# Three-layer graph attention on one core: logits without their mask matmul, target row by transposes

### Which function is being tuned?

```python
mask = adjacency_matrix.astype(jnp.float32) + jnp.eye(n, dtype=jnp.float32) > 0
for l in range(3):
    si = x @ attn_w[l, :d]
    sj = x @ attn_w[l, d:]
    scores = si[:, :, None] + sj[:, None, :] + attn_b[l]
    scores = jnp.where(scores >= 0, scores, 0.2 * scores)
    scores = jnp.where(mask, scores, -jnp.inf)
    attn = jax.nn.softmax(scores, axis=-1)
    agg = jnp.einsum('bij,bjd->bid', attn, x)
    h = layernorm(x + agg, g1[l], beta1[l])
    ff = gelu(h @ W1[l] + b1[l]) @ W2[l] + b2[l]
    x = layernorm(h + ff, g2[l], beta2[l])
# the last layer, _L1, once:
# the same kind of scores from Wh, softmax, the 16 largest of each row kept, aggregation, elu
```

### Which lines change?

The target row no longer comes from four matmuls of split parts per graph: two transposes of the broadcast column write it once per graph (`scores`), and the mask no longer passes through TensorE. The mask is built ahead of `residual2` of its step, with the value -9e15 where there is no edge. VectorE makes `SLOPE` times the row plus the mask (`logits`), ScalarE's relu now writes to a separate tile (`edges`, in the memory of `g_raw`), one graph after the other in turn with VectorE, and `least` subtracts the two and takes the row minimum in one instruction per tile; the exponentials take the scale -1. The first two of the four products for the target column go between the last `feed_low`s of the step. GpSimd's `gather_bias` waits for the row minimum in place of `x_lo`. The last graph-attention layer keeps its scheme.

```diff
@@ -45,6 +45,8 @@
     SLOPE = 0.2
     TOP = 16
     RING = 4
+    NO_EDGE = -9e15
+    HUGE = 3e38
     DMA = 16
     VEC = ("w_src", "w_dst", "gamma1", "beta1", "b2", "gamma2", "beta2")
     NV = len(VEC)
...
@@ -125,8 +126,7 @@
 
         top8, next8 = top_lists[:, 0], top_lists[:, 1]
 
-        neg_ident = top_lists[:, :, :, :].rearrange("p l c e -> p (l c e)").bitcast(BF16)
-
+        edges = g_raw[:, :, :].rearrange("p s (c n) -> p (s c) n", n=N)
 
         wh_hi = [gt_hi[:, 2 * i:2 * i + 2, :].rearrange("p f (c d) -> p (f c) d", d=D)
                  for i in range(2)]
...
@@ -307,7 +306,7 @@
 
                 if not (isinstance(u, int) and u == GROUPS):
                     wait_alone(sp, mask_loaded, DMA * (u - GROUPS))
-                wait_alone(sp, scores_done, u - 1)
+                wait_alone(sp, logits_done, GRAPHS * (u - 1))
                 sp.dma_start(mask[:, bass.ds(u % 2, 1), :, :].rearrange("p s c n -> p (s c n)"),
                              mask_dram[bass.ds(u % GROUPS, 1), :, :].rearrange("g p n -> (g p) n")
                              ).then_inc(mask_loaded, DMA)
@@ -481,7 +480,7 @@
             def gather_bias(l, u, follows=True):
                 wait_alone(pool, norm1_done, u + 1)
                 if follows:
-                    wait_alone(pool, x_split, u + 2)
+                    wait_alone(pool, max_done, u + 2)
                 if not (isinstance(u, int) and u < 2):
                     wait_alone(pool, res2_done, 2 * (u - 1))
                 hb = h_bias[:, bass.ds(u % 2, 1), :, :].rearrange("p s c d -> p (s c) d")
...
@@ -603,18 +605,19 @@
             def edge_scores(u):
                 act.wait_ge(scores_done, u + 1)
                 act.wait_ge(src_done, u + 1)
-                if not (isinstance(u, int) and u == 0):
-                    act.wait_ge(pt_done, u)
-                for c in range(TILES):
-                    ins = nc.scalar.activation(prob[:, c, :], s_ps[:, c, :], ACT.Relu,
-                                               bias=src_b[:, c:c + 1], scale=1.0 - SLOPE)
-                ins.then_inc(edges_done, 1)
-
-            def exps(u):
+                for b in (1, 0):
+                    if b == 0:
+                        act.wait_ge(logits_done, GRAPHS * u + 1)
+                    for c in range(b * NB, (b + 1) * NB):
+                        ins = nc.scalar.activation(edges[:, c, :], s_ps[:, b * NB, :], ACT.Relu,
+                                                   bias=src_b[:, c:c + 1], scale=1.0 - SLOPE)
+                    ins.then_inc(edges_done, 1)
+
+            def exps(u, scale=-1.0):
                 act.wait_ge(max_done, u + 1)
                 for c in range(TILES):
                     ins = nc.scalar.activation(prob[:, c, :], prob[:, c, :], ACT.Exp,
-                                               bias=neg_max[:, c:c + 1],
+                                               bias=neg_max[:, c:c + 1], scale=scale,
                                                accum_out=row_sum[:, c:c + 1])
                 ins.then_inc(exp_done, 1)
...
@@ -796,27 +799,15 @@
                                            stop=(last and n == len(pairs) - 1))
                 return ins
 
-            def scores(u, layer_0=False):
-
-                if layer_0:
-                    pe.wait_ge(mask_made, u + 1)
-                else:
-                    pe.wait_ge(mask_loaded, DMA * (u - GROUPS + 1))
-                pe.wait_ge(dst_done, u + 1)
+            def scores(u):
+
+                pe.wait_ge(target_done, u + 1)
                 for b in range(GRAPHS):
-
-                    tiles = slice(b * NB, (b + 1) * NB)
-                    nc.tensor.matmul(s_ps[:, tiles, :].rearrange("p c n -> p (c n)"), neg_diag[:, :],
-                                     mask[:, bass.ds(u % 2, 1), tiles, :].rearrange(
-                                         "p s c n -> p (s c n)"), start=True, stop=False)
                     for j in range(NB):
-                        for part in (dst_hi, dst_lo):
-                            at = b * NB + j
-                            ins = nc.tensor.matmul(
-                                s_ps[:, tiles, j * P:(j + 1) * P],
-                                part[:, at:at + 1].to_broadcast([P, P]),
-                                ident_r[:, :].unsqueeze(1).to_broadcast([P, NB, P]),
-                                start=False, stop=(part is dst_lo and j == NB - 1))
+                        at = b * NB + j
+                        ins = nc.tensor.transpose(s_ps[:, b * NB, j * P:(j + 1) * P],
+                                                  src_dst[:, 1, at:at + 1].to_broadcast([P, P]),
+                                                  ident[:, :])
                 ins.then_inc(scores_done, 1)
 
             def transpose_prob(u, ready, to=st_ps):
...
@@ -1062,21 +1050,17 @@
             def enter_mask(g, adjacency):
 
                 dve.wait_ge(adj_loaded, DMA * (g + 1))
+                for i in range(NB):
+                    own = adjacency[:, i:TILES:NB, i * P:(i + 1) * P]
+                    ins = nc.vector.tensor_tensor(
+                        own, own, ident[:, :].unsqueeze(1).to_broadcast([P, GRAPHS, P]), ALU.add)
+                ins.then_inc(own_marked, 1)
                 if not (isinstance(g, int) and g < 2):
-                    dve.wait_ge(scores_done, g - 1)
                     dve.wait_ge(mask_stored, DMA * (g - 1))
-                at = bass.ds(g % 2, 1)
+                dve.wait_ge(own_marked, g + 1)
                 nc.vector.tensor_scalar(
-                    mask[:, at, :, :].rearrange("p s c n -> p (s c) n"), adjacency,
-                    0.0, None, ALU.is_le).then_inc(edges_marked, 1)
-                dve.wait_ge(edges_marked, g + 1)
-                for i in range(NB):
-                    own = mask[:, at, i:TILES:NB, i * P:(i + 1) * P].rearrange(
-                        "p s c n -> p (s c) n")
-                    ins = nc.vector.tensor_tensor(
-                        own, adjacency[:, i:TILES:NB, i * P:(i + 1) * P],
-                        neg_ident.unsqueeze(1).to_broadcast([P, GRAPHS, P]), ALU.is_le)
-                ins.then_inc(mask_made, 1)
+                    mask[:, bass.ds(g % 2, 1), :, :].rearrange("p s c n -> p (s c) n"), adjacency,
+                    0.0, NO_EDGE, ALU.is_le, ALU.mult).then_inc(mask_made, 1)
 
             def adj_in_h_bias(g):
                 return h_bias[:, g % 2, :, :].bitcast(I32)
@@ -1088,23 +1072,14 @@
 
             products = g_raw[:, :, :].bitcast(BF16).rearrange("p s (c n) -> p c s n", c=TILES)
 
-            def node_products(rows, s, w):
-
-                for c in range(TILES):
+            def node_products(rows, s, w, c0=0, c1=TILES):
+
+                for c in range(c0, c1):
                     ins = nc.vector.scalar_tensor_tensor(
                         products[:, c, s, :], rows(c), 1.0, w, ALU.mult, ALU.mult,
                         accum_out=src_dst[:, s, c:c + 1])
                 return ins
 
-            def split_target(u, ins):
-
-                ins.then_inc(target_done, 1)
-                dve.wait_ge(target_done, u + 1)
-                nc.vector.tensor_copy(dst_hi[:, :], src_dst[:, 1, :]).then_inc(dst_hi_done, 1)
-                dve.wait_ge(dst_hi_done, u + 1)
-                nc.vector.tensor_tensor(dst_lo[:, :], src_dst[:, 1, :], dst_hi[:, :].bitcast(F32),
-                                        ALU.subtract).then_inc(dst_done, 1)
-
             def keep_source(u, ins, bias):
 
                 ins.then_inc(source_done, 1)
@@ -1115,10 +1090,12 @@
             def layer_row(l, name):
                 return vec[:, bass.ds(l, 1), VEC.index(name), :].rearrange("p l d -> p (l d)")
 
-            def target_scores(l, u, layer_0=False):
-                wait_input(dve, u, layer_0)
-                split_target(u, node_products(lambda c: tile_state(u, c), 1,
-                                              layer_row(l, "w_dst")))
+            def target_scores(l, u, layer_0=False, c0=0, c1=TILES):
+                if c0 == 0:
+                    wait_input(dve, u, layer_0)
+                ins = node_products(lambda c: tile_state(u, c), 1, layer_row(l, "w_dst"), c0, c1)
+                if c1 == TILES:
+                    ins.then_inc(target_done, 1)
 
             def source_scores(l, u):
                 keep_source(u, node_products(lambda c: tile_state(u, c), 0,
@@ -1130,11 +1107,38 @@
                 nc.vector.tensor_tensor(x_lo[:, :, :], unit_state(u), x_hi[:, :, :].bitcast(F32),
                                         ALU.subtract).then_inc(x_split, 1)
 
+            def logits(u, layer_0=False):
+                if layer_0:
+                    dve.wait_ge(mask_made, u + 1)
+                else:
+                    dve.wait_ge(mask_loaded, DMA * (u - GROUPS + 1))
+                dve.wait_ge(scores_done, u + 1)
+                if not (isinstance(u, int) and u == 0):
+                    dve.wait_ge(pt_done, u)
```

(78 more changed lines are left out.)

### Where does the old version spend its time?

One profiled execution on the slowest core, in us unless ns is written; L12 is line 12 of the kernel. 1 busy time (PEld: TensorE's weight loads), 2 busy tenths in 40 slices (PEclk: granted clock), 3 DMA queues, 4 the chain that ended last, 5 costly groups with the idle time before them and its releaser, 6 DMA issues.

```text
span 1784.9 us, 35481 instructions
## 1 busy us (share of the span) xinstructions
PE 1641.2 (92%) x11040; PEld 1516.3 (85%) x11040; DVE 1434.9 (80%) x3741; ACT 1245.7 (70%) x2457; POOL 882.5 (49%) x727
## 2 busy tenths in 40 slices
PE   3799999999999999999999999999999987777773
PEld 3799999999989999999999899999999876667763
DVE  6688888888787777777777877777777579889984
ACT  3787787878767777777776777777777556666663
POOL 2355555555454444454454544454544666555542
PEclk7899999999999999999999999999999998899996
DMA  5111010101010000000001100000000022222101
GB/s 188 61 58 59 29 59 29 59 32 39 13 31 12 6 12 6 12 12 6 12 6 54 36 12 6 12 9 8 12 6 0 25 95 72 82 94 71 59 24 36
DMA packets 54505, 64.76 MB, mean 36 GB/s; under 512 B 2624, under 2 KB 47168, under 8 KB 54336
## 3 DMA queue, kind: packets, MB, share of 16 engines
q1 hardware_dynamic: 54464, 64.25, 11.1%
HBM read 51.66 MB, written 12.58 MB: 36 GB/s over the span
## 4 chain that ended last, share of the span: by engine, by line
PE 79%; DVE 15%; issue 2%; ACT 2%; POOL 1%; DVEq 0%; DMA 0%; POOLq 0%; SPq 0%; ACTq 0%
PE y_ps L793 10%; PE y_ps L795 10%; PE y_ps L794 10%; PE z_ps L793 10%; PE z_ps L794 10%; PE z_ps L795 10%; DVE prob L1354 5%; PE s_ps L793 3%; PE s_ps L795 3%; PE s_ps L794 3%; PE s_ps L815 2%; PE s_ps L828 2%; PE z_ps L849 2%; PE z_ps L828 2%; DVE g_raw L1342 2%
## 5 line engine op out<-in xcount | busy, mean ns | idle before, releaser
L793 PE MATMUL y_ps<-w_hi,gt_hi 128*128 128x256 f32 x1536 | 439.5, 286 | 0.0
L795 PE MATMUL y_ps<-w_hi,gt_lo 128*128 128x256 f32 x1536 | 435.5, 284 | 0.0
L794 PE MATMUL y_ps<-w_lo,gt_hi 128*128 128x256 f32 x1536 | 435.5, 284 | 0.0
L649 ACT ACTIVATE z_ps<-z_ps,b_col 128x512 f32<-128x512 f32 x384 | 254.2, 662 | 144.4 <-PE z_ps L795 129.3
L1179 DVE TENSOR_TENSOR gt_lo<-z_ps,gt_hi 128x512 fp32r<-128x512 f32 x384 | 263.1, 685 | 97.9 <-ACT gt_hi L652 96.1
L793 PE MATMUL z_ps<-ht_hi,w_hi 128*128 128x512 f32 x768 | 305.1, 397 | 9.6 <-DVE ht_lo L1173 8.6
L794 PE MATMUL z_ps<-ht_lo,w_hi 128*128 128x512 f32 x768 | 300.7, 392 | 0.0
L795 PE MATMUL z_ps<-ht_hi,w_lo 128*128 128x512 f32 x768 | 299.6, 390 | 0.0
L794 PEld LDWEIGHTS y_ps<-w_lo,gt_hi 128*128 128x128 f32 x1536 | 295.6, 192 | 1.9
L793 PEld LDWEIGHTS y_ps<-w_hi,gt_hi 128*128 128x128 f32 x1536 | 295.4, 192 | 1.9
L795 PEld LDWEIGHTS y_ps<-w_hi,gt_lo 128*128 128x128 f32 x1536 | 295.4, 192 | 0.0
(11 more groups left out here) (126 smaller groups left out, 4101.3 us busy)
## 6 DMA issues: line engine op xcount, KB each, us to landing
h_bias<-in_adj SPq DMA_DIRECT2D x19, 512.0 KB, 5.2
state<-in_x SPq DMA_DIRECT2D x16, 512.0 KB, 3.6
mask<-mask_store SPq DMA_DIRECT2D x32, 256.0 KB, 2.6
w_raw<-in_x SPq DMA_DIRECT2D x16, 512.0 KB, 4.5
out_x<-state SPq DMA_DIRECT2D x16, 512.0 KB, 3.3
w_raw<-in_adj SPq DMA_DIRECT2D x13, 512.0 KB, 4.4
w_raw<-in_w SPq DMA_DIRECT2D x12, 512.0 KB, 4.1
mask_store<-mask SPq DMA_DIRECT2D x16, 256.0 KB, 4.2
```

The source lines that it names most:

```text
L649: nc.scalar.activation(z_ps[:, f % RING, :], z_ps[:, f % RING, :], ACT.Gelu, bias=b1_col[:, bass.ds(l * FB + f, 1)]).then_inc(g_done, 1)
L793: nc.tensor.matmul(out_ap, l_hi, r_hi, start=(first and n == 0), stop=False)
L794: nc.tensor.matmul(out_ap, l_hi, r_lo, start=False, stop=False)
L795: ins = nc.tensor.matmul(out_ap, l_lo, r_hi, start=False, stop=(last and n == len(pairs) - 1))
```

### How long did it take before?

| | before |
|---|---|
| median of 3 runs | 1776.37 us |
| lowest and highest | 1772.1 and 1786.55 us |
| the profiled execution: its own time, its span | 1786.66 us, 1784.9 us |
| TensorE (PE) busy | 1641.2 us, 92% |
| VectorE (DVE) busy | 1434.9 us, 80% |
| ScalarE (ACT) busy | 1245.7 us, 70% |
| GpSimd (POOL) busy | 882.5 us, 49% |
| granted TensorE clock, mean share | 0.964 |
| chain that ended last | PE 79%, DVE 15% |

### What was expected?

The prediction took TensorE to bound the steady steps; 32 us from layers two and three and 4 us from the first gave 1776 - 36 = 1740 us, 8 times in 10 between 1729 and 1755 us.

### Did it help?

The edit saved 1.5% of the run time.

| | before | after |
|---|---|---|
| median, 4 runs each | 1781.46 us | 1754.58 us |
| lowest and highest | 1772.1 and 1787.22 us | 1749.44 and 1756.29 us |
| the profiled execution: its time, its span | 1786.66, 1784.9 us | 1754.51, 1751.5 us |

The ratio is 0.9854, with a 95% interval of 0.9815 to 0.9893: 1.5% faster, where the forecast was 2.0% (1740 us against 1776). In 19 later executions the kernel before had a median of 1778.38 us.

The account below looks back on a forecast made before the run.

Parts of the forecast that it names:

- The main cause: TensorE's scores in layers two and three: four transposes at 0.44 us replace 1.41 us of matmuls; 33 x 0.97 = 32 us.
- The step that failed: First layer, 13 steps that build a mask: ht_lo 0.5 to 1 us late, so little gain, 13 x 0.3 = 4 us.
- VectorE's own stretch in front of ht_lo: On VectorE, two logits and four reductions cost about 2.7 us against 2.45 us before, but start earlier.
- the strongest way to a loss: GpSimd's bias work, some 3 us later, costs TensorE over 1 us every step: about 1790 us; slower by over 1%: 0.03.
- The moved products: Two target products fit VectorE's idle time before the last gelu splits (0.67 us before the last); the contraction should not wait.
- The last stage: End phase of the kernel: hardly changes, since the last layer keeps its scheme.

### Why was the prediction right in the later layers and wrong in the first?

The forecast was 1740 us, a gain of 36 us on 1776 us: 32 us in the two later layers, 4 us in the first. Measured was 1754.58 us, 26.9 us less than the 1781.46 us of the kernel before in the same runs (ratio 0.9854, 0.9815 to 0.9893); by the median of 19 later executions of the kernel before, 1778.38 us, the gain is 23.8 us.

**The main cause, forecast rightly.** The two transposes per graph took 0.44 us a step where the matmuls of mask and split target took 1.41 us. In layers two and three TensorE works without a gap, so each of the 28 steady steps fell by what TensorE lost, from 28.47 to 27.51 us: 27.0 us in all. From the end of the mask-building steps to the end of the three layers the time fell from 950.2 and 953.3 us, in two executions of the kernel before, to 920.6 us: 29.6 to 32.7 us against the 32 forecast. The forecast counted 33 steps at 0.97 us. What the 28 do not give comes from the steps around the two changes of layer, which took 125.9 and 129.0 us in the two executions before and 123.2 us after. That the sum comes so near is partly luck.

**The step that failed: the first layer.** The prediction said that the 13 steps there that build a mask would gain 0.3 us each, with ht_lo, the low part that TensorE's next step needs, 0.5 to 1 us late. They lost 0.61 us each, 7.9 us in all (370.2 to 378.1), with ht_lo 1.35 us late and TensorE waiting some 1.25 us a step. Against the forecast that is 11.9 us, more than the 9 us by which the gain fell short. (The other 5 us between 1740 and 1754.58 us are the kernel before, taken as 1776 us and measured as 1781.46.) Two terms were wrong.

The first is VectorE's own stretch in front of ht_lo. The prediction charged the new logits and minima 2.7 us of work against the 2.45 us of the old row maximum and said that they start earlier. The 2.7 us were right, and the earlier start holds in the later layers, where the old row maximum waited 1.59 us for ScalarE. In the first layer it waited for nothing, and the new order waits 0.49 us, since ScalarE's second pair of relus needs VectorE's logits first. Set against TensorE's scores, in one step before and one after: VectorE begins this stretch (with x_lo, the low part of the input rows) 0.95 us earlier; the mask in front adds 1.32 us, the stretch from the residual to ht_lo 0.76 us, and TensorE comes 0.97 us sooner for the result. 1.32 + 0.76 + 0.97 - 0.95 = 2.1 us, which turns 0.75 us to spare into 1.35 us late.

The second is the loop behind it, from one step's row minimum to the next. The prediction named GpSimd's later bias product as the strongest way to a loss, in every layer. It put the delay at some 3 us; set against the start of x_lo the product begins 7.1 us later than before in the first layer (319.58 behind 310.83, where it was 307.72 behind 306.10) and 4.4 us later in the others (1053.19 behind 1047.12, was 1116.95 behind 1115.32). Only in the first layer does this close a loop longer than TensorE's work: there the chain runs from the row minimum through GpSimd's bias product and roots to VectorE's norm, 319.17 to 328.27 us, and on VectorE, with 0.7 us idle, to the next minimum 20.0 us later; 9.1 + 20.0 = 29.1 us is the step. The norm waits only 0.19 us for the root, since ScalarE's exponentials and gelus, which start on the same row minimum, take nearly as long; so a faster GpSimd alone should give about 0.2 us by my estimate. That was not tried.

Two runs show that VectorE's part of this loop sets the step. With the mask work nearly left out, VectorE was spared 0.73 us and the step fell by 0.72 us, to 28.36 (one execution). With the input statistics (1.78 us) moved from in front of the minimum to behind ht_lo, the step fell to 27.51 us, TensorE waited no more, and the kernel took 1735.28 us (ratio 0.9757, 0.9715 to 0.9798): the 0.96 us per step were there to be had in the first layer too.

**The moved products, right in sum.** The prediction put two of VectorE's four products for the target row into its idle time before the last gelu splits. They fit there, though in the first layer one of them takes 1.17 us in place of 0.41, since GpSimd's cast runs beside it. With all four put back together behind the splits the kernel took 1773.56 us: TensorE waited 1.8 us a step in place of 1.25, and after nine of the 13 waits its clock was halved.

**The parts of the change that hold each other.** With the mask put back behind ht_lo alone the kernel took 1789.99 us, and with GpSimd's bias product started on x_lo alone 1843.05 us (one execution). In both, an instruction of VectorE that reads two tensors from SBUF met GpSimd's product: the mask's additions took 4.52 and 3.92 us in place of 0.75, and TensorE waited up to 3.1 and 4.3 us a step. The mask's place in front and the bias product's late start keep them apart.

**The last stage, forecast as unchanged.** The last graph-attention layer took 373.0 us after, and 384.6 and 374.7 us in two executions of the kernel before. Whoever has only the first trace would book 11.6 us to the change, of which the second takes 9.9 away.

### What carries over to other kernels?

Here a cut of TensorE's work paid in full where TensorE paced the step, and nothing where another loop was within reach: before forecasting, look in each stage for how much later the next engine in the loop may be, and add up what the change puts in front of its results. When an engine is busy from one handover to the next, move the work that nobody waits for (here 1.78 us of statistics) behind the result that the others wait for. Before moving an instruction of VectorE that reads two SBUF tensors, see what GpSimd does at the new place.

### What did the runs show of the hardware?

VectorE and GpSimd do not share but block. An instruction of VectorE with two SBUF operands that comes while GpSimd's product (2.40 us) runs does not run somewhat more slowly, it ends 0.28 us after GpSimd's does: one minimum takes 2.61 us for 0.42 (ends at 1135.07 and 1134.79 us), the mask's two additions beside two products 4.52 us for 0.75 (347.82 and 347.54 us). With one operand in PSUM (the logits, 1.28 us for both) or with a single operand (statistics, 1.40 us) the same neighbour costs nothing. The Trainium skill, "SBUF — State Buffer", section "SBUF: two separate sides", calls the port pair of the two an exclusive lock that the one that starts first holds for its whole instruction; the traces agree for GpSimd's products, with these numbers. Not every instruction of GpSimd holds VectorE up: in the second trace of the kernel before, four products with two SBUF operands took their 1.67 us from 1497.66 us on, though GpSimd's work on the last layer's mask ran until 1498.33 us:

```profile
1495.55 2.78 POOL L555 TENSOR_SCALAR mask<-h_bias 128x1024 bf16<-128x1024 int32 x1 [0.17 <-issue]
```

TensorE's granted clock stayed at 1.00 after waits of up to 1.3 us in the first layer of the changed kernel. With the products together it went to 0.50 (1.2 GHz) after nine of 13 waits of 1.78 to 1.81 us. There it cost 1.6 us on top of the wait, so half a microsecond more of waiting cost some 2 us in most steps.
